# SyncE's count of zeroed ranges, moved in between the issues of the zeros, in a graph network on one Trainium2 core

### What is the reference?

```python
src = jax.random.randint(key2, (50000,), 0, 3125)
dst = jnp.minimum((3125 * jax.random.uniform(key3, (50000,)) ** 2.0).astype(jnp.int32), 99999)
_o = jnp.argsort(dst, stable=True)
src, dst = src[_o], dst[_o]
...
a_in  = jax.ops.segment_sum(feat_in[src] * iw[:, None], dst, num_segments=N)
a_out = jax.ops.segment_sum(feat_out[dst] * ow[:, None], src, num_segments=N)
```

### Which lines change?

SP no longer counts all ranges behind the last slab. When it comes to the first slab of range g (g from 2 to 6), it first waits for range g - 2 and counts it; the last two ranges are counted behind the last slab as before. The number and order of transfers stay. No other engine's program changes.

```diff
             slabs = [0] * NR
+
+            def range_done(r):
+                sp.wait_ge(zero_in[r], 16 * (slabs[r] + (r == 0)))
+                sp.sem_inc(S["ranges_zeroed"], 1)
             for j in range(3 * DUMP // SLAB + 1):
                 k = REPEAT if j < 3 * DUMP // SLAB else LAST_ZERO
                 g = min(r for r in range(NR) if j * SLAB < 3 * N * COLS * (r + 1) or r == NR - 1)
+                if g >= 2 and not slabs[g]:
+                    range_done(g - 2)
                 slabs[g] += 1
                 sp.dma_start(flat_cells[j * SLAB:j * SLAB + 128 * ZERO * k].rearrange("(p k a) -> p k a", p=128, k=k),
                              zero_block.unsqueeze(1).to_broadcast([128, k, ZERO])).then_inc(zero_in[g], 16)
-            for r in range(NR):
-                sp.wait_ge(zero_in[r], 16 * (slabs[r] + (r == 0)))
-                sp.sem_inc(S["ranges_zeroed"], 1)
+            for r in (NR - 2, NR - 1):
+                range_done(r)
```

### Where does the old version spend its time?

How to read it: one execution, slowest core, us unless ns; L and a number is a source line. 1 busy time by engine, 2 the same in 40 slices (tenths; PEclk the granted TensorE clock), 3 DMA queues, 4 the chain that set the end, 5 groups by cost and what they waited for, 6 DMA issues and landing times.

```text
span 3134.0 us, 38477 instructions
## 1 busy us (share of the span) xinstructions
PE 2612.0 (83%) x15409; PEld 1444.4 (46%) x15409; DVE 1689.7 (54%) x1880; ACT 1264.4 (40%) x2580; POOL 821.0 (26%) x629
## 2 busy tenths in 40 slices
PE   3646888888888519999988799989999989899896
PEld 2323444444444314544444445555556655555543
DVE  6488999999999715555555453121122252223314
ACT  0117777777777317666666322011011121212203
POOL 3000077878887862322222000000000000000000
PEclk9777999999999859999999899999999999999897
DMA  9999932222222247777776523323322223332341
GB/s 299 378 403 405 398 27 19 19 16 18 18 19 15 4 92 238 253 241 241 241 236 197 152 64 111 107 76 99 107 86 98 78 92 123 109 115 94 97 147 62
DMA packets 210339, 438.27 MB, mean 140 GB/s; under 512 B 85004, under 2 KB 128765, under 8 KB 209929
## 3 DMA queue, kind: packets, MB, share of 16 engines
q1 hardware_dynamic: 133504, 404.68, 38.3%
q0 software_dynamic: 60368, 17.44, 6.8%
q10 hardware_dynamic: 16281, 13.61, 1.8%
HBM read 287.68 MB, written 147.98 MB: 139 GB/s over the span
## 4 chain that ended last, share of the span: by engine, by line
PE 49%; POOL 14%; SPq 11%; DMA 8%; issue 6%; DVE 6%; ACT 4%; ACTq 1%; DVEq 0%; POOLq 0%
PE psum L1123 25%; POOL cell_mat L564 14%; PE psum L1071 11%; SPq L393 11%; PE psum L1003 6%; DMA cell_mat<-ROW 6%; ACT Q L707 3%; PE psum L1017 2%; DVE Q L1506 2%; DMA Q<-cell_mat 1%; PE psum L1140 1%; ACT Q L698 1%; PE psum L1150 1%; PE psum L1028 1%; DVE ROW L1500 1%
## 5 line engine op out<-in xcount | busy, mean ns | idle before, releaser
L1123 PE MATMUL psum<-FR 125*128 125x500 f16 (+1 forms) x4200 | 823.3, 355 | 20.8 <-DVE FR L1560 20.8
L1461 DVE TENSOR_SCALAR AR<-Q,ROW 128x3125 f16<-128x3125 f16 x391 | 722.5, 1902 | 8.1 <-PE psum L960 0.9
L564 POOL DMA_INDIRECT cell_mat<-ROW x391 | 611.5, 1564 | 314.3 <-SPq L397 162.6
L955 PE MATMUL psum<-AR,Q 128*128 128x500 f16 x2346 | 570.7, 379 | 139.0 <-DVE AR L1461 122.6
L1123 PEld LDWEIGHTS psum<-FR 125*128 125x128 f16 x4200 | 387.6, 98 | 430.0 <-issue 45.4
L1587 DVE SCALAR_TENSOR_TENSOR Q<-psum,small,ROW 128x1000 f32<-128x1000 f32 (+1 forms) x42 | 48.2, 1147 | 713.8 <-PE psum L1123 713.7
L1506 DVE SCALAR_TENSOR_TENSOR Q<-Q,small 125x1000 f16<-125x1000 f32 (+1 forms) x175 | 250.6, 1436 | 252.0 <-ACT Q L707 251.7
L955 PEld LDWEIGHTS psum<-AR,Q 128*128 128x128 f16 x2346 | 198.9, 98 | 361.4 <-DVE AR L1461 129.9
L707 ACT ACTIVATE Q<-Q,small 125x1000 f16<-125x1000 f32 (+1 forms) x175 | 262.1, 1497 | 106.4 <-DMA Q<-cell_mat 105.6
L1071 PE MATMUL psum<-wl,Q 128*125 128x256 f32 (+1 forms) x1100 | 286.8, 401 | 5.7 <-ACT Q L764 3.0
L573 POOL CAST Q<-Q 128x500 f16<-128x500 f32 (+1 forms) x175 | 172.7, 987 | 431.9 <-DMA Q<-cell_mat 425.6
(11 more groups left out here) (303 smaller groups left out, 2758.9 us busy)
## 6 DMA issues: line engine op xcount, KB each, us to landing
cell_mat<-SA SPq DMA_DIRECT2D x38, 3000.0 KB, 29.2
Q<-cell_mat SPq DMA_DIRECT2D x150, 750.0 KB, 5.3
FR<-count_mat SPq DMA_DIRECT2D x180, 625.0 KB, 3.8
count_mat<-Q SPq DMA_DIRECT2D x150, 125.0 KB, 4.9
FR<-in_edge_attr POOLq DMA_DIRECT2D x13, 960.0 KB, 10.0
Q<-in_edge_attr SPq DMA_DIRECT2D x34, 256.0 KB, 2.7
cell_mat<-ROW POOLq DMA_INDIRECT x391
Q<-cell_mat SPq DMA_DIRECT2D x25, 187.5 KB, 2.6
```

Source lines behind the costliest of these rows:

```text
L564: pool.indirect_dma_start(out=cell_mat, out_offset=bass.IndirectOffsetOnAxis(ap=at[c % VALS][:, k:k + 1], axis=0), in_=vals[c % VALS][:, k ...
L955: pe.matmul(a, own_attr, onehot[t % 3][:, t0:t0 + nt], start=t == 0, stop=t == ET - 1, skip_group_check=True)
L1123: last = pe.matmul(a[:, hh, 0:w], parts[:, c, t, f], slot(m, j)[0:P, i_, :], start=t == 0 and c == 0, stop=t == NT - 1 and c == 1, skip_gr ...
L1461: dve.tensor_scalar(onehot[t % 3], iota16, dst_c[:, t:t + 1], None, ALU.is_equal).then_inc(S["onehot_ready"], 1)
```

### How fast was the old version?

| | |
|---|---|
| median of 3 runs | 3136.09 us (3133.57 to 3142.41) |
| the profiled execution | 3135.89 us, its span 3134.0 us |
| PE busy | 2612.0 us, 83% of the span |
| DVE busy | 1689.7 us, 54% |
| ACT busy | 1264.4 us, 40% |
| POOL busy | 821.0 us, 26% |
| queue of SP (zeros, loads, stores) | 404.68 MB, 38.3% of the 16 DMA engines' span |
| mean granted TensorE clock | 0.944 |

### What was predicted before the run?

POOL's scatters were taken to bound the kernel: starting 93.0 us earlier, with some 53 us lost to slow scatters beside zeros, they end 39.9 us earlier. So 3135.9 - 39.9 = 3096 us, range 3086 to 3114.

### What happened to the run time?

Run time went down by 1.4%.

The changed kernel takes 3094.6 us as median of 4 runs (3090.1 to 3096.7), against 3136.1 us before: ratio 0.986, 95% interval 0.985 to 0.988, some 41 us less. The forecast was 3096 us with a range of 3086 to 3114.

The account below looks back on a forecast made before the run.

Parts of the forecast that it names:

- SP's count lets POOL start, and then DVE is waited for: POOL's first scatter: with range 0 counted early it waits for DVE's values, starting at 291.1, 93.0 us earlier.
- The new waits cost SP nothing: SP's counts between slabs: each asks for slab j - 7, while the queue holds about 3.7 slabs, so no cost.
- A scatter's price beside zeros: POOL's scatters while zeros run: R = 3.8 us each, against 1.935 us without zeros.
- the sum: POOL's scatters: 32.2 beside zeros, the other 357.8 take 692.3 us, last start 1105.8, 39.9 us less.
- n: Number of scatters that run beside the zeros from 291.1 on, predicted 32.2.
- What a scatter takes from the zeros: DMA engines beside the zeros: 0.43 us of all engines per scatter, so zeros end at 413.5, not 399.7.
- the pace behind the zeros: POOL's scatters after the zeros end: 1.935 us each.
- Rival 1: Scatters slip through the zeros, R = 2.65, and DVE's values bound the end: gain 46.9, 3089 us; chance 0.12.
- Rival 2: Scatters wait for all zeros queued ahead, R = 14.5: gain 3.0, 3133 us; chance 0.10.
- Rivals 3 and 4: Change does nothing, near 3136 us (0.04); TensorE's clock falls in the stretch after the scatters, 3146 us (0.04).

Follow-up runs that it names:

- the kernel with the first count alone: Changed kernel with only range 0 counted early, ahead of slab 13, all other counts behind the last slab: 3088.9 us, again 3096.1 us.
- The tight variant: Changed kernel with each range waited for ahead of the next range's first slab, one range back instead of two: 3107.9 us.
- at slab 31: Changed kernel with range 0 counted ahead of slab 31 and the other ranges behind the last slab: 3110.3 us.
- the half pieces: Changed kernel with zeros written in pieces of 2000 bytes in place of 4000, same slabs and bytes: 3124.7 us.
- the kernel with one slab out: Changed kernel where, from slab 25 on, SP issues a slab only when the one before has landed: 3102.6 us.

### Why was the prediction right, point by point?

- **SP's count lets POOL start, and then DVE is waited for.** Shown by POOL's wait, and by the kernel with the first count alone. The start was at 288.6, predicted 291.1; the difference is DVE's first values, at 287.7 and not 290.5. They came between 287.0 and 290.5 in the traces with an undisturbed front, before and after. (In the earlier trace rows POOL says 8, 6 where DVE ends, not 8, 5; nothing hangs on it.)
- **The new waits cost SP nothing.** The slabs kept their pace, and SP waited only behind the last. The tight variant shows the price when the cover is gone: 13 to 19 us in all, a part of which is DVE's late first values.
- **A scatter's price beside zeros** was the term least well founded: 3.8 us, from one pair in a thinning queue. It measured 4.06, and 4.01 to 4.10 in the other traces of this kernel and the two with the first count alone early or at slab 31. With 4.06 in the sum, n = 29.9, zeros done at 412.6, last start 1109.4: 3.6 us later than predicted.
- **What a scatter takes from the zeros** was mis-sized the other way: 0.43 us, from a stretch without zeros. The zeros ended at 402.5 and not at 413.5. Between the two traces their end moved by 2.8 us over 24 more scatters, 0.12 us each. With 0.12 and 4.06, n = 27.6 and the last start is 1104.3. So the two errors, 3.6 us one way and 5.0 the other, nearly cancelled. What is left came from the pace behind the zeros (1.943 and not 1.935 us, 2.9 us later) and the earlier start (some 1 us earlier). That the last start came out at 1105.8 to the tenth is luck: two traces of one kernel, that with the first count alone, differ by 7.5 us in it.
- **Rival 1** (DVE's bound) didn't come about: the last start was 1105.8, and DVE's chunk 47 at 1068.3 would have allowed 1068.3 + 0.66 + 14 x 1.94 = 1096, so some 10 us more were to be had at most. It left out the wait for the first packet, and its one packet of zeros a turn isn't borne out by the half pieces. **Rival 2** (waiting for all that is queued) is refuted by the pairs of 8 us while a slab took 29.9 from issue to landing, and by the kernel with one slab out. **Rivals 3 and 4** didn't come about; the granted clock behind the scatters was 0.97 (1125 to 3093 us) and 0.96 before (1163 to 3134), and that stretch kept its length.

Of the Trainium skill (DMA: Bandwidth & Descriptors, Queues, rings and completion order), on which both rivals drew: it says that a turn between queues is a whole packet, typically 9 to 17 descriptors, and rival 1 took a single piece of zeros for a turn. One piece a turn fits the 2.0 us of the changed kernel and not the 2.2 us of the half pieces; how much a turn holds isn't shown here. Its rule on the completion count, taken for all that is queued, isn't borne out by any run here; taken for the writes under way, no run here tests it.

### What carries over to other kernels?

A signal for work that has long been done, but is counted only behind the last of a row of issues, is worth moving in between; asking for what was issued further back than the queue holds makes the wait free, and one range nearer cost 13 to 19 us here. Don't price the gain by the earlier start alone: what starts early shares the DMA engines with what used to run alone, and here 95 us of earlier start came to 40 us. Price it by how many of the waiting steps fit into the shared stretch, at their slower pace, times their pace later, less what the shared stretch grows: 24 more scatters at 1.94 us, less 3.6 for the later end and 2.9 for the pace, are the 40 us.

### What was not expected of the hardware?

- Beside a queue of zeros that fills the 16 DMA engines, a scatter's first packet came 4.9 us after the start and not 2.1, and its 144 packets of 12 bytes and less took 2.0 us and not 0.6. Halving the pieces of zeros shortened neither. With one slab out at a time the first packet came after 6.0 us beside a slab and after 2.1 us in the gaps.
- The scatters hardly slowed the zeros: some 0.12 us each, though they take 0.43 us of all engines when alone. Beside the zeros their own packets took half of that, 5.4% of 91.5 us for 22 scatters (291 to 382.5 us, POOL's queue), 0.22 us each, and the shares of all queues there add up to more than 100%, so packets of different queues overlap in time.

```profile
q0 software_dynamic: 3168, 0.04, 5.4%
```

- Pieces of 2000 bytes took 0.097 us each, pieces of 4000 bytes 0.158 us: the same bytes took 22% longer in DMA time.
